# Queries loaded by group of heads, rows of ones written by GpSimd, projections ordered by input block

## The chip, the core and the metric

The kernel runs on one core of a Trainium2 chip. The metric is the device time of one execution in microseconds (us). TensorE (PE in the profile) multiplies matrices; VectorE (DVE), ScalarE (ACT) and GpSimd (POOL) work on data in SBUF, and all but GpSimd on PSUM. SyncE (SP) issues nearly all DMAs here, from one queue. Each engine runs its own list of instructions in order and waits on semaphores for the others.

## The reference, cut to what matters

Two layers run over `x` of 2 x 256 rows of 256 numbers. Both attentions read a context of 2 x 4096 rows.

```
x = x + xattn0(layernorm(x), ctx)    # 16 heads of 16, bias by relative position
x = x + mamba(layernorm(x))          # convolution, 16-state scan, y @ W_out
x = x + rwkv_mix(layernorm(x))       # r * (relu(k)^2 @ W_v)
x = x + xattn1(layernorm(x), ctx, mask)   # softmax(q k / 4, masked) v, then @ Wo
x = x + rwkv_time(layernorm(x))      # scan, (r * wkv) @ out_w
x = x + ffn(layernorm(x))            # quantized up, gate and down
```

## The kernel before

**Stages.** One program runs, in order: keys and values of layer 0 (16 chunks of 512 context rows), attention 0, the Mamba stage "ssm" (the keys and values of layer 1 are made inside its loop), "mix", attention 1, the time-mixing stage "tm" and the feed-forward. A layer norm (`ln_dve`, `ln_pool`, `ln_pe`, `ln_act`) stands before each stage; they are counted 0 to 5, so norm 2 stands before mix and norm 3 before attention 1. In a norm VectorE takes the statistics (L376, L379, L381), GpSimd raises to the power -1/2 (`ln_pool`, L392), VectorE writes the normalized rows `xn` in four instructions (L384), and TensorE transposes them (L398).

**Queries.** q is made on TensorE (L411), split on VectorE into three bf16 parts (L421 to L429), stored to DRAM (`q_store`, L434), and read back by `q_load` (L441) into `Qz`: six DMAs, each to 16 partitions, for all 16 heads (512 bf16 numbers, 1 KB, per head and partition). `at_pe` (L710) waits for all six in attention 1; in layer 0 the wait stands at L1640. In layer 0 SP issues `q_load` in the middle of the loop over context chunks, between stores of keys (L262) and loads of context (L250); in attention 1 it stands behind `q_store` and ahead of further loads of values (L470) and keys (L463).

**Attention.** Heads go in four groups of four; a step is one group and one batch. For each step there are 64 "units": a matmul of queries by 512 keys into a bank (L501) and a maximum over it on VectorE (L587 in layer 1, L581 and L584 in layer 0). In attention 1 all 64 units of the first step run ahead of the loop, then come the scores (L533), exp on ScalarE (L666) and the values (L546). The key tile `Kz` has, under its 96 rows of key parts, three rows of ones (partitions 96 to 98), which meet the row maxima kept in `Qz`. `at_act_ones` (L755) writes them on ScalarE, one head and one batch an instruction. In layer 0 these lie between chunks. For layer 1 the space of `Kz` holds other tiles until `rows_proj` and `mask_done` say that it is free, and `at_act` writes all eight at its start; `at_pe` waits for `at_ones` (L717) before the first scores.

**Projections.** `proj_pe` (L817) multiplies four row tiles by the output weights of ssm (four input blocks), mix (two) and tm (two). Its outer loop goes over row tiles, and it starts when all input blocks are there. `proj_dve` (L825) adds the result to `x` in two instructions, each for two row tiles. The input blocks of ssm are written by L1052, one VectorE instruction for each.

**GpSimd** between ssm and attention 1 runs norm 2, norm 3, and then `wq_pool` (L1241 to L1245), which rounds the weights of the feed-forward.

Of the kernel before, what the change touches and what calls it, by code (L numbers as in the profile page):

```python
# [14 lines left out]
B, T, D = 2, 256, 256  # L15
S = 4096
H, DH = 16, 16
R = B * T
RT = R // 128
KC = D // 128  # L20
# [56 lines left out]
def build(nc, A, out):  # L77
    ctx = ExitStack()
    with ctx:
# [5 lines left out]
        def sem(name):  # L85
            if name not in sems:
                sems[name] = ctx.enter_context(nc.semaphore(name))
            return sems[name]
# [345 lines left out]
                e.dma_start(q_dram[L][part].rearrange("(h p) r -> p h r", h=2), qpart[L][part])\  # L434
                    .then_inc(sem("q_stored"), 16)

        def q_load(e, L):

            e.wait_ge(sem("q_stored"), 3 * 16 * (L + 1))
            for rows, part in enumerate([0, 0, 0, 1, 1, 2]):  # L440
                e.dma_start(Qz[DH * rows:DH * rows + DH, :].rearrange("p (h r) -> p h r", h=H),  # L441
                            q_dram[L][part].rearrange("(h d) r -> d h r", d=DH)).then_inc(sem("q_loaded"), 16)

# [42 lines left out]
        def at_pe_unit(e, L, k, u, bank=None):  # L488
            g, b = divmod(k, 2)
            q, hh, tt, c = unit(u)  # L490
            if u % (UNITS // 4) == 0:
                e.wait_ge(sem(f"at_k{b}{q}"), 48 * (NG * L + g + 1))

            n = UNITS * k + u
            since = (n - DONE) % UNITS if n >= UNITS + DONE else UNITS
            if since == 2:
                e.wait_ge(sem("at_qrows"), at_count(L, k - 1, 2, 2))
            else:
                e.wait_ge(sem("at_seen"), at_count(L, k, UNITS, u + 1 + (since < 2)))
            o = (HG * g + hh) * R + b * T + tt * 128  # L500
            e.matmul(PS[:, unit_bank(k, u) if bank is None else bank, :], Qz[0:ROWS, o:o + 128],  # L501
                     Kz[b][0:ROWS, hh, c * CH:c * CH + CH], start=True, stop=True).then_inc(sem("at_unit"), 1)
# [204 lines left out]
                at_load(e, L, (g, 0), 1)  # L707

        def at_pe(e, L):
            e.wait_ge(sem("q_loaded"), 6 * 16 * (L + 1))  # L710
            if L == 1:
                for u in range(UNITS):
                    at_pe_unit(e, L, 0, u)
            for u in range(DONE):
                at_pe_unit(e, L, 1, u)
            at_pe_rows(e, L, 0)
            e.wait_ge(sem("at_ones"), B * HG * (L + 1))  # L717
            for u in range(DONE, DONE + 2):
                at_pe_unit(e, L, 1, u)
            for i in range(2):  # L720
                at_pe_scores(e, L, 0, i)
            for u in range(DONE + 2, LEAD):
                at_pe_unit(e, L, 1, u)
            for k in range(STEPS):
                at_pe_step(e, L, k)
# [27 lines left out]
        def at_act_ones(e, b, hh):  # L753

            e.activation(Kz[b][ROWS:KROWS, hh, :], onesf[ROWS:KROWS, 0:1].broadcast_to([3, S]), ACT.Identity)\  # L755
                .then_inc(sem("at_ones"), 1)

        def at_act(e, L):
            if L == 1:
                e.wait_ge(sem("rows_proj"), PROJ["ssm"] + RT)  # L760
                e.wait_ge(sem("mask_done"), 16)
                for hh in range(HG):
                    for b in range(B):
                        at_act_ones(e, b, hh)
            at_act_rows(e, L, 0)
            for k in range(STEPS):
                at_act_step(e, L, k)
            at_act_out(e, L, STEPS - 1)
# [45 lines left out]

        PROJ = {"ssm": 0, "mix": RT, "tm": 2 * RT}

        def proj_pe(e, lhs, w, n):  # L817

            for r in range(RT):
                for m_ in range(n):  # L820
                    m = e.matmul(PS[:, 2 + r // 2, (r % 2) * D:(r % 2) * D + D], lhs(m_, r), w[:, m_, :],  # L821
                                 start=(m_ == 0), stop=(m_ == n - 1))
                m.then_inc(sem("rows_proj"), 1)

        def proj_dve(e, name):  # L825
            for rr in range(RT // 2):
# [14 lines left out]
        def ssm_pe(e):  # L841
            e.wait_ge(sem("ln_T"), 4)
            e.wait_ge(sem("ld_mid"), 16 * 5)
            for m_ in range(2 * DC):
                if m_ >= 4:
                    e.wait_ge(sem("ssm_xr"), m_ - 3)
                for k in range(KC):
                    m = e.matmul(PS[:, (2 + m_) % 4, :], win[:, k, m_ * 128:m_ * 128 + 128], xnT[:, k, :],
                                 start=(k == 0), stop=(k == KC - 1))
                m.then_inc(sem("ssm_in"), 1)  # L850

            e.wait_ge(sem("ssm_xr"), 2 * DC)
            e.wait_ge(sem("ssm_xc"), DC)
            for k in range(DC):
                m = e.matmul(PS[:, 2, :], wx[:, k, 0:1].broadcast_to([128, 128]), xc[:, k, :],
                             start=(k == 0), stop=(k == DC - 1))
            m.then_inc(sem("ssm_zps"), 1)
            for k in range(DC):
                m = e.matmul(PS[0:2 * NS, 3, :], wx[:, k, 1:1 + 2 * NS], xc[:, k, :],
                             start=(k == 0), stop=(k == DC - 1))  # L860
            m.then_inc(sem("ssm_bcps"), 1)
            e.wait_ge(sem("ssm_dt"), 1)
            e.wait_ge(sem("ssm_bcp"), 3)
            e.wait_ge(sem("c_dve"), 2)

            for m_ in range(2):
                e.wait_ge(sem("ssm_xcd"), m_ + 1)
                e.matmul(PS[:, m_, :], identf[:, :], xcd[:, m_, :], start=True, stop=False,
                         skip_group_check=True).then_inc(sem(f"ssm_hfree{m_}"), 1)

            def spread_b(n):

                e.wait_ge(sem("ssm_hc"), 4 * n + 4)
                e.wait_ge(sem("ssm_bcopied"), n + 1)
                e.matmul(PS[:, 7, :], bcsel[0:96, bass.ds(n, 1)].broadcast_to([96, 128]), bcp,
                         start=True, stop=True).then_inc(sem("ssm_b"), 1)

            def spread_c(n, more):

                e.wait_ge(sem("ssm_hc"), 4 * n + 8)  # L880
                if more:
                    e.wait_ge(sem("ssm_bcopied"), n + 3)
                e.matmul(PS[:, 7, :], bcsel[0:96, bass.ds(n + NS, 1)].broadcast_to([96, 128]), bcp,
                         start=True, stop=True).then_inc(sem("ssm_c"), 1)

            def y_sum(n):
                for m_ in range(2):
                    e.wait_ge(sem("ssm_hc"), 4 * n + m_ + 9)
                    e.matmul(PS[:, m_, :], identf[:, :], hc[:, m_, :], start=False, stop=True,
                             skip_group_check=True).then_inc(sem(f"ssm_hfree{m_}"), 1)  # L890

            def slot(i, s, more=True):
                n = 2 * i + s
                if more:
                    spread_b(n + 1)
                kv_pe(e, 1, i, s, lambda place: spread_c(n, more) if place == 1 else None)
                y_sum(n)

            spread_b(0)
            ssm_slots(e, slot)  # L900
            e.wait_ge(sem("ssm_yg"), DC)
            proj_pe(e, lambda m_, r: yg[:, m_, r * 128:r * 128 + 128], wout, DC)

        def ssm_act(e):
            for m_ in range(2 * DC):
# [187 lines left out]
        def mix_pe(e):  # L1093
# [9 lines left out]
            for r in range(RT):  # L1103
# [1 line left out]
                    m = e.matmul(PS[:, (5, 7)[r // 2], (r % 2) * D:(r % 2) * D + D], xr[:, c, r * 128:r * 128 + 128],  # L1105
                                 wr[:, c, :], start=(c == 0), stop=(c == KC - 1))
                m.then_inc(sem("mix_rps"), 1)
            e.wait_ge(sem("mix_ka"), 2)
            proj_pe(e, lambda m_, r: ka[:, m_, r * 128:r * 128 + 128], wval, KC)

        def mix_act(e):
            for m_ in range(2):
# [67 lines left out]
        def tm_pe(e):  # L1180
            e.wait_ge(sem("ln_T"), 10)
            e.wait_ge(sem("ld_tm"), 48)
            for w, bank, name in ((wval1, 2, "tm_v"), (wrec1, 4, "tm_r")):
                for m_ in range(2):
                    for c in range(KC):
                        m = e.matmul(PS[:, bank + m_, :], w[:, c, m_ * 128:m_ * 128 + 128], xnT[:, c, :],
                                     start=(c == 0), stop=(c == KC - 1))
                    m.then_inc(sem(name), 1)
            e.wait_ge(sem("tm_w"), 2)
            proj_pe(e, lambda m_, r: t1[:, m_, r * 128:r * 128 + 128], wout1, KC)  # L1190

        def tm_act(e):
            for m_ in range(2):
# [221 lines left out]
        def _(sp):  # L1415
# [3 lines left out]
            for i in range(NCH // 2):  # L1419

                if i == 2:
                    q_load(sp, 0)
                if i == 3:
                    sp.wait_ge(sem("bias_stored"), 16)
                    bias_load_rows(sp, (0, 0), first=True)
# [56 lines left out]
            for j in range(3):  # L1482
                wq_load(sp, j)
            q_store(sp, 1)
            q_load(sp, 1)
            for q in range(4):
                at_load_values(sp, 1, (0, 0), 0, q)
                at_load_keys(sp, 1, (0, 0), 1, q)
            for q in range(4):
                at_load_values(sp, 1, (0, 0), 1, q)  # L1490
            at_load_all(sp, 1)
# [9 lines left out]
        def _(pool):  # L1501
# [14 lines left out]
            ln_pool(pool, 1)  # L1516
            ssm_pool(pool)
            ln_pool(pool, 2)
            ln_pool(pool, 3)
            wq_pool(pool)  # L1520
            ln_pool(pool, 4)
            ln_pool(pool, 5)
# [100 lines left out]
        def _(pe):  # L1623
# [13 lines left out]
            with pe.Fori(1, 4) as i:  # L1637
                for s in range(2):
                    kv_pe(pe, 0, i, s)
            pe.wait_ge(sem("q_loaded"), 6 * 16)  # L1640
            for i in range(4, 8):
                for s in range(2):
                    kv_pe(pe, 0, i, s, early_units(at_pe_unit, pe, i, s, (0, 2, 4, 6, 8)))
# [111 lines left out]
```

## Time and profile before

| | |
|---|---|
| Time, median of 3 runs | 1411.46 us (1409.7 to 1416.26) |
| Profiled execution, its own time | 1413.51 us |
| Its span | 1411.7 us |
| PE busy | 1253.6 us (89%) |
| DVE busy | 1024.8 us (73%) |
| ACT busy | 927.0 us (66%) |
| POOL busy | 203.0 us (14%) |
| DMA, mean | 114 GB/s |
| Longest chain, by engine | PE 64%, DVE 13%, issue 12%, ACT 6% |

[...] Only waits on the chain count. The span lies 1.8 us below the execution's own time.

### The profile page before, as it was taken

How to read it: one execution, taken by the hardware profiler on the slowest of the kernel's cores; microseconds unless marked ns; L12 is line 12 of the kernel's file. 1: busy time of each engine (PE TensorE's matmuls, PEld its weight loads, DVE VectorE, ACT ScalarE, POOL GpSimd, SP SyncE). 2: the span in 40 equal slices, each digit the busy share in tenths (PEclk: the TensorE clock that was granted, in tenths of full speed). 3: DMA queues.
4: the chain of work that ended last, by engine and by line, in shares of the span. 5: the costliest groups of instructions: out<-in, count | busy, mean ns of one | idle time of the engine just before them, and what ended most of it. 6: DMA issues, size and time to landing. Idle time of an engine off the chain costs nothing.

```text
span 1411.7 us, 25663 instructions
## 1 busy us (share of the span) xinstructions
PE 1253.6 (89%) x8952; PEld 649.6 (46%) x8952; DVE 1024.8 (73%) x2276; ACT 927.0 (66%) x1203; POOL 203.0 (14%) x183
## 2 busy tenths in 40 slices
PE   7759999999999999789998539999999999998745
PEld 3436544444444445345555311445444444443523
DVE  3318799999999951479998449778778778763256
ACT  2317757667766775267664190999999999999304
POOL 2212200000000000069995040000000000000000
PEclk9979989999999999999999755999999999999976
DMA  4998785455545310127776874144343443300000
GB/s 150 216 250 275 246 206 115 96 124 114 129 93 114 62 63 31 37 84 244 250 259 196 205 115 104 36 88 81 73 92 69 85 84 70 62 22 2 1 0 15
DMA packets 100683, 160.97 MB, mean 114 GB/s; under 512 B 8496, under 2 KB 57136, under 8 KB 100064
## 3 DMA queue, kind: packets, MB, share of 16 engines
q1 hardware_dynamic: 99088, 158.13, 45.4%
q10 hardware_dynamic: 1488, 1.42, 0.4%
q8 instruction: 67, 1.10, 0.3%
q14 instruction: 40, 0.33, 0.1%
HBM read 114.34 MB, written 45.18 MB: 113 GB/s over the span
## 4 chain that ended last, share of the span: by engine, by line
PE 64%; DVE 13%; issue 12%; ACT 6%; POOL 2%; DMA 1%; DVEq 1%; SPq 1%; POOLq 0%; ACTq 0%
PE PS L546 17%; PE PS L501 16%; PE PS L533 15%; PE PS L525 4%; PE PS L274 3%; ACT Pz L666 2%; PE PS L283 2%; DVE Vz L1031 2%; DVE OT L1039 2%; DVE Kz L1031 1%; DMA Pz<-in_ctxT 1%; ACT Pz L664 1%; PE PS L791 1%; PE PS L821 1%; PE PS L785 1%
## 5 line engine op out<-in xcount | busy, mean ns | idle before, releaser
L666 ACT ACTIVATE Pz<-PS 128x1024 f32<-128x1024 f32 x488 | 483.2, 1018 | 110.9 <-PE PS L533 108.4
L587 DVE CUSTOM_DVE_ANT_0 Pz<-PS,Tz 128x512 bf16<-128x512 f32 x512 | 334.4, 689 | 88.0 <-PE PS L501 83.2
L501 PE MATMUL PS<-Kz,Qz 96*128 96x512 bf16 x1024 | 365.9, 401 | 31.6 <-issue 21.2
L533 PE MATMUL PS<-Qz,Kz 99*128 99x256 bf16 x2048 | 313.1, 274 | 5.1 <-ACT Pz L664 3.0
L584 DVE TENSOR_REDUCE mx<-PS 128x1 f32<-128x512 f32 x448 | 289.6, 687 | 13.8 <-PE PS L501 13.2
L546 PE MATMUL PS<-Pz,Vz 128*17 128x256 f32 x4096 | 271.4, 383 | 0.2
L533 PEld LDWEIGHTS PS<-Qz,Kz 99*128 99x128 bf16 x2048 | 192.9, 98 | 129.5 <-ACT Pz L664 10.4
L501 PEld LDWEIGHTS PS<-Kz,Qz 96*128 96x128 bf16 x1024 | 99.4, 98 | 196.8 <-DVE mx L587 78.6
L546 PEld LDWEIGHTS PS<-Pz,Vz 128*17 128x17 f32 x4096 | 94.1, 97 | 132.0 <-issue 63.4
L670 ACT ACTIVATE PS<-Tz 128x512 f32<-128x512 bf16 x240 | 144.3, 601 | 7.6
L525 PE MATMUL PS<-Tz,identb 128*128 128x512 bf16 x272 | 104.8, 385 | 8.7 <-ACT Pz L666 8.5
L352 POOL TENSOR_TENSOR Pz<-Pz 128x512 bf16<-128x512 f32 x64 | 79.1, 1246 | 145.4 <-ACT Pz L314 145.2
L392 POOL TENSOR_TENSOR rstd<-vare,nhalf 128x4 f32<-128x4 f32 x6 | 6.1, 1013 | 590.7 <-DVE vare L381 590.7
L274 PE MATMUL PS<-Pz,Vz 128*128 128x512 f32 x128 | 64.0, 624 | 21.6 <-DMA Pz<-in_ctxT 15.2
L331 DVE TENSOR_TENSOR Pz<-PS,Pz 128x512 f32<-128x512 f32 x32 | 21.9, 688 | 58.3 <-ACT Pz L299 58.3
L283 PE MATMUL PS<-Kz,Pz 128*128 128x256 f32 x256 | 62.0, 385 | 2.5 <-ACT Pz L309 1.4
L299 ACT ACTIVATE Pz<-PS 128x512 bf16<-128x512 f32 x32 | 19.1, 597 | 67.0 <-DMA k_parts<-Pz 34.2
L937 ACT ACTIVATE PS<-Kz,acoef 128x510 f32<-128x510 f32 x64 | 42.8, 686 | 29.7 <-DVE Kz L1031 16.3
L283 PE MATMUL PS<-Vz,Pz 128*128 128x256 f32 x256 | 61.5, 383 | 0.7 <-ACT Pz L309 0.6
L274 PE MATMUL PS<-Pz,Kz 128*128 128x512 f32 x128 | 61.9, 606 | 0.0
L283 PEld LDWEIGHTS PS<-Kz,Pz 128*128 128x128 f32 x256 | 47.5, 190 | 28.3 <-ACT Pz L309 14.9
L581 DVE CUSTOM_DVE_ANT_0 Tz<-PS,Tz 128x512 bf16<-128x512 f32 x64 | 43.9, 686 | 19.3 <-PE PS L501 18.3
(218 smaller groups left out, 1211.1 us busy)
## 6 DMA issues: line engine op xcount, KB each, us to landing
k_parts<-Pz SPq DMA_DIRECT2D x192, 128.0 KB
Kz<-k_parts SPq DMA_DIRECT2D x64, 384.0 KB, 4.8
v_ones<-Pz SPq DMA_DIRECT2D x32, 544.0 KB, 4.9
Vz<-v_ones SPq DMA_DIRECT2D x64, 272.0 KB, 6.0
Pz<-in_ctxT SPq DMA_DIRECT2D x32, 512.0 KB, 5.8
Kz<-k_parts SPq DMA_DIRECT2D x64, 256.0 KB, 5.5
Kz<-k_parts SPq DMA_DIRECT2D x64, 128.0 KB, 5.9
Kz<-in_mask_pieces SPq DMA_DIRECT2D x16, 512.0 KB, 5.8
```

The source lines that it names most:

```text
L274: m = e.matmul(PS[:, 4 + half, :], wk[L][:, k, half * 128:half * 128 + 128], ctxb(s)[:, k, :], start=(k == 0), stop=(k == KC - 1))
L283: m = e.matmul(PS[:, 6, st * D:st * D + D], ctxb(s)[:, k, t * 128:t * 128 + 128], wv[L][:, k, :], start=(k == 0), stop=(k == KC - 1))
L352: e.tensor_tensor(kb(s, half, 2), kres(half), kb(s, half, 1), ALU.subtract)\
L501: e.matmul(PS[:, unit_bank(k, u) if bank is None else bank, :], Qz[0:ROWS, o:o + 128], Kz[b][0:ROWS, hh, c * CH:c * CH + CH], start=True, ...
L525: e.matmul(PS[:, bank, :].rearrange("p (h t) -> p h t", h=2), identb[:, :], maskTs[:, i:i + 1, :].broadcast_to([128, 2, T]), start=True, s ...
L533: m = e.matmul(PS[:, bank, o:o + T], Kz[b][0:KROWS, hh, i * 128:i * 128 + 128], Qz[0:KROWS, q:q + T], start=(L == 0), stop=True, skip_grou ...
L546: m = e.matmul(PS[32 * hh:32 * hh + VW, 6, 0:T], Vz[:, b, o:o + VW], probs(i)[:, hh * T:hh * T + T], start=(i == 0), stop=(i == NT - 1), s ...
L581: e.tensor_tensor_reduce(bjunk[:, u % 3, :], ps, bias_rows[:, hh, o:o + CH][:, ::-1], 1.0, LOWEST, ALU.add, ALU.max, to).then_inc(sem("at_ ...
L584: e.tensor_reduce(to, ps, AX.X, ALU.max).then_inc(sem("at_seen"), 1)
L587: e.tensor_tensor_reduce(junk[:, u % 3, :], ps, masks[:, tt, c * CH:c * CH + CH], 1.0, LOWEST, ALU.add, ALU.max, to).then_inc(sem("at_seen ...
L666: m = e.activation(probs(i), PS[:, 2 * (i % 2):2 * (i % 2) + 2, :].rearrange("p a n -> p (a n)"), ACT.Exp)
L670: e.activation(PS[:, 2 * (i % 2) + 1, :].rearrange("p (h t) -> p h t", h=2), maskTs[:, i + 2:i + 3, :].broadcast_to([128, 2, T]), ACT.Iden ...
```

## The change

`q_load` takes one group of heads: six DMAs of a quarter of the size, on a semaphore of the group. Layer 0 issues all four groups where the one load stood. Attention 1 issues group 0 there, and groups 1 to 3 behind the loads of keys for batch 1. The first unit of each group waits for its own group. The eight ScalarE instructions for the ones of layer 1 become two GpSimd memsets, one for each batch, the first behind norm 2, the second behind norm 3. `proj_pe` goes over input blocks outside and row tiles inside, and waits for each input block by itself.

```
-        def q_load(e, L):
+        def q_load(e, L, g):
             e.wait_ge(sem("q_stored"), 3 * 16 * (L + 1))
             for rows, part in enumerate([0, 0, 0, 1, 1, 2]):
-                e.dma_start(Qz[DH * rows:DH * rows + DH, :].rearrange("p (h r) -> p h r", h=H),
-                            q_dram[L][part].rearrange("(h d) r -> d h r", d=DH)).then_inc(sem("q_loaded"), 16)
+                to = Qz[DH * rows:DH * rows + DH, HG * R * g:HG * R * g + HG * R].rearrange("p (h r) -> p h r", h=HG)
+                of = q_dram[L][part, HG * DH * g:HG * DH * g + HG * DH, :].rearrange("(h d) r -> d h r", d=DH)
+                e.dma_start(to, of).then_inc(sem(f"q_loaded{g}"), 16)
...
+            if b == 0 and u == 0:
+                e.wait_ge(sem(f"q_loaded{g}"), 6 * 16 * (L + 1))
...
-            e.wait_ge(sem("q_loaded"), 6 * 16 * (L + 1))
...
+        def at_pool_ones(e, b):
+            e.wait_ge(sem("rows_proj"), PROJ["ssm"] + RT)
+            e.wait_ge(sem("mask_done"), 16)
+            e.wait_ge(sem("ln_rstd"), 3 + b)
+            e.memset(Kz[b][ROWS:KROWS, :, :], 1.0).then_inc(sem("at_ones"), HG)
+            e.wait_ge(sem("at_ones"), B * HG + HG * (b + 1))
+
         def at_act(e, L):
-            if L == 1:
-                e.wait_ge(sem("rows_proj"), PROJ["ssm"] + RT)
-                e.wait_ge(sem("mask_done"), 16)
-                for hh in range(HG):
-                    for b in range(B):
-                        at_act_ones(e, b, hh)
...
-        def proj_pe(e, lhs, w, n):
-            for r in range(RT):
-                for m_ in range(n):
+        def proj_pe(e, lhs, w, n, ready, count):
+            for m_ in range(n):
+                e.wait_ge(sem(ready), count + m_ + 1)
+                for r in range(RT):
                     m = e.matmul(PS[:, 2 + r // 2, (r % 2) * D:(r % 2) * D + D], lhs(m_, r), w[:, m_, :],
-                                 start=(m_ == 0), stop=(m_ == n - 1))
-                m.then_inc(sem("rows_proj"), 1)
+                                 start=(m_ == 0 and r % 2 == 0), stop=(m_ == n - 1), skip_group_check=True)
+                    if m_ == n - 1:
+                        m.then_inc(sem("rows_proj"), 1)
...
             ln_pool(pool, 2)
+            at_pool_ones(pool, 0)
             ln_pool(pool, 3)
+            at_pool_ones(pool, 1)
             wq_pool(pool)
```

GpSimd's list from norm 2 on, before (L392 is `ln_pool`, L1241 to L1245 is `wq_pool`):

```order
L392 TENSOR_TENSOR rstd<-vare,nhalf 128x4 x2
L1241 ISA
L1241 TENSOR_SCALAR OT<-OT,fsc 128x2048
L1243 TENSOR_SCALAR OT<-OT 128x2048
L1245 TENSOR_SCALAR Tz<-OT 128x2048
```

The same place after the change (L765 is the memset in `at_pool_ones`):

```order
L392 TENSOR_TENSOR rstd<-vare,nhalf 128x4
L765 MEMSET Kz 3x16384
L392 TENSOR_TENSOR rstd<-vare,nhalf 128x4
L765 MEMSET Kz 3x16384
L1244 ISA
L1244 TENSOR_SCALAR OT<-OT,fsc 128x2048
```

Each norm's power is now followed by a memset of 16384 elements on each of three partitions.

SP's list at the head of attention 1, before (L434 stores queries, L441 loads them, L463 loads keys, L470 values):

```order
L434 DMA q_parts<-Qz 128x2x512 x3
L441 DMA Qz<-q_parts 16x16x512 x6
L470 DMA Vz<-v_ones 128x544
L463 DMA Kz<-k_parts 48x4x1024
L463 DMA Kz<-k_parts 32x4x1024
L463 DMA Kz<-k_parts 16x4x1024
```

After, with the end of the loads of keys (L443 is the load of queries, L464 of keys, L471 of values):

```order
L434 DMA q_parts<-Qz 128x2x512 x3
L443 DMA Qz<-q_parts 16x4x512 x6
L471 DMA Vz<-v_ones 128x544
...
L464 DMA Kz<-k_parts 32x4x1024
L464 DMA Kz<-k_parts 16x4x1024
L443 DMA Qz<-q_parts 16x4x512 x18
L471 DMA Vz<-v_ones 128x544 x4
```

Six quarter-size loads stand where the six full ones stood, and the other 18 have gone behind the keys of batch 1.

## Rows read from the trace of the kernel before

**Rows 1.** The chain that ended last, ssm to attention 1: start us, us, what.

```profile
782.64 1.03 POOL rstd L392
783.70 0.42 DVE xn L384
...
825.75 14.59 issue
```

**Rows 2.** Timeline, head of attention 1: start us, us, engine line.

```profile
817.89 28.14 ACT L755 ACTIVATE Kz<-onesf 3x4096 bf16<-3x4096 f32 x8
...
825.46 2.78 SPq L441 DMA_DIRECT2D Qz<-q_parts  x6
...
882.10 1.20 ACT L640 ACTIVATE Qz<-PS 3x512 bf16<-3x512 f32 x2 [36.07 <-PE PS L512]
```

**Rows 3.** DMA issues, count, KB each, us to landing: first, sixth query load there.

```profile
Qz<-q_parts SPq DMA_DIRECT2D x1, 256.0 KB, 4.3
...
Qz<-q_parts SPq DMA_DIRECT2D x1, 256.0 KB, 12.3
```

**Rows 4.** Four 64 KB loads to 16 partitions each: timeline, then DMA issues.

```profile
569.90 1.73 SPq L1461 DMA_DIRECT2D wo_pad<-in_wo  x4
...
wo_pad<-in_wo SPq DMA_DIRECT2D x4, 64.0 KB, 2.3
```

**Rows 5.** SP's timeline around the query load of layer 0.

```profile
55.71 4.28 SPq L441 DMA_DIRECT2D Qz<-q_parts  x6
...
61.49 0.42 SPq L250 DMA_DIRECT2D Pz<-in_ctxT  x1
61.96 12.21 SPq L262 DMA_DIRECT2D k_parts<-Pz  x6
```

**Rows 6.** The chain there; windows: PE, PEld, DVE, ACT, POOL, clock, DMA share, GB/s.

```profile
61.49 16.97 DMA Pz<-in_ctxT
...
62.00:72.30 10.30, 1.37 (x7) 0.86 (x5) 1.45 (x3) 1.08 (x2) 2.26 (x2) 0.67 1.14 131
```

**Rows 7.** Timeline around the projections of ssm, mix and tm.

```profile
766.25 1.27 DVE L1052 TENSOR_TENSOR Kz<-PS,Qz 128x512 f32<-128x512 f32 x2
767.30 1.26 POOL L979 TENSOR_TENSOR Tz<-Tz,OT 128x512 f32<-128x512 f32 x1
767.45 2.26 DVE L1052 TENSOR_TENSOR Kz<-Tz,Qz 128x512 f32<-128x512 f32 x2
...
769.77 10.02 PE L821 MATMUL PS<-Kz 128*128 128x256 f32 x32 [4.93 <-DVE Kz L1052]
...
800.87 3.62 PE L821 MATMUL PS<-Pz,Qz 128*128 128x256 f32 x16
...
1360.18 6.61 PE L821 MATMUL PS<-Kz 128*128 128x256 f32 x16 [5.67 <-DVE Kz L1219]
```

**Rows 8.** Window of 1 us there: PE, PEld, DVE, ACT, POOL, clock, DMA, GB/s.

```profile
768.00:769.00 1.00, 0.00 (x0) 0.00 (x0) 1.00 (x1) 0.00 (x0) 0.56 (x1) 0.87 0.19 32
```

**Rows 9.** Timeline of DVE and POOL where both are busy, two places.

```profile
47.87 2.27 POOL L352 TENSOR_TENSOR Pz<-Pz 128x512 bf16<-128x512 f32 x2 [4.62 <-ACT Pz L314]
49.15 1.03 DVE L1582 CAST bcsel<-bcself 96x32 bf16<-96x32 f32 x1
...
621.75 2.72 POOL L352 TENSOR_TENSOR Pz<-Pz 128x512 bf16<-128x512 f32 x2
...
623.38 1.64 DVE L1066 TENSOR_SCALAR Tz<-Kz 128x1024 int32 x1
```

**Rows 10.** Lines by source: duration ns min/median/max, first and last start us.

```profile
L1066 DVE TENSOR_SCALAR Tz<-Kz x16: 679/680/1641, 623.4 to 765.6; 128x1024 int32 x14, 128x1024 bf16<-128x1024 int32 x2
L384 DVE TENSOR_SCALAR xn<-x,mv,rstd x24: 404/407/415, 8.1 to 1371.7; 128x256 f32<-128x256 f32 x24
L1609 DVE TENSOR_TENSOR x<-x,Pz x4: 418/418/419, 823.2 to 824.2; 128x256 f32<-128x256 f32 x4
L1506 POOL MEMSET onesf<- x1: 205/205/205, 2.3 to 2.3; 128x128 f32 x1
L1507 POOL MEMSET wo_pad<- x1: 955/955/955, 2.4 to 2.4; 128x1024 f32 x1
```

More of the change, by code:

```diff
@@ L900, in ssm_pe @@
             ssm_slots(e, slot)
-            e.wait_ge(sem("ssm_yg"), DC)
-            proj_pe(e, lambda m_, r: yg[:, m_, r * 128:r * 128 + 128], wout, DC)
+            proj_pe(e, lambda m_, r: yg[:, m_, r * 128:r * 128 + 128], wout, DC, "ssm_yg", 0)
         def ssm_act(e):
@@ L1107, in mix_pe @@
                 m.then_inc(sem("mix_rps"), 1)
-            e.wait_ge(sem("mix_ka"), 2)
-            proj_pe(e, lambda m_, r: ka[:, m_, r * 128:r * 128 + 128], wval, KC)
+            proj_pe(e, lambda m_, r: ka[:, m_, r * 128:r * 128 + 128], wval, KC, "mix_ka", 0)
         def mix_act(e):
@@ L1188, in tm_pe @@
                     m.then_inc(sem(name), 1)
-            e.wait_ge(sem("tm_w"), 2)
-            proj_pe(e, lambda m_, r: t1[:, m_, r * 128:r * 128 + 128], wout1, KC)
+            proj_pe(e, lambda m_, r: t1[:, m_, r * 128:r * 128 + 128], wout1, KC, "tm_w", 0)
         def tm_act(e):
@@ L1421, in _ @@
                 if i == 2:
-                    q_load(sp, 0)
+                    for g in range(NG):
+                        q_load(sp, 0, g)
                 if i == 3:
@@ L1484, in _ @@
             q_store(sp, 1)
-            q_load(sp, 1)
+            q_load(sp, 1, 0)
             for q in range(4):
@@ L1488, in _ @@
                 at_load_keys(sp, 1, (0, 0), 1, q)
+            for g in range(1, NG):
+                q_load(sp, 1, g)
             for q in range(4):
@@ L1639, in _ @@
                     kv_pe(pe, 0, i, s)
-            pe.wait_ge(sem("q_loaded"), 6 * 16)
             for i in range(4, 8):
```

## The prediction

> **What bounds the kernel now.** I read the engines' busy shares first (TensorE 89%), then the chain that ended last, and then the timeline where the edits lie. Two thirds of the chain are TensorE's, in the two attentions, whose inner loops the change leaves alone. It touches three seams. Between ssm and attention 1 the chain has no slack: VectorE's four gating multiplies, the projection, norm 2, mix, norm 3, the queries. Behind them come 14.59 us in which nothing on the chain computes [rows 1]; TensorE waits there for the queries' loads, and VectorE for TensorE. In layer 0 the chain passes through a context load that takes 16.97 us [rows 6]. So the questions are how long the new GpSimd work holds VectorE at norms 2 and 3, what the smaller query loads save at the head of attention 1, and what they cost in layer 0.
>
> **Queries in attention 1.** The six loads are issued from 825.46 to 828.24 [rows 2]. The first lands 4.3 us after its issue, at 829.8; the sixth, issued at about 827.8, 12.3 us later, at 840.1 [rows 3]. That is 10.3 us for five loads, 2.07 us for 256 KB to 16 partitions. What is left of the first one's 4.3 us is 2.2 us of latency. If the time goes with the bytes, a load of 64 KB takes 0.52 us. Then the six of group 0 land at 825.46 + 2.2 + 6 x 0.52 = 830.8; the last issue gives 827.8 + 2.2 + 0.5 = 830.5. TensorE starts 840.1 - 830.8 = **9.3 us** earlier. The nearest rows for a small load are the four of 64 KB for `wo_pad`: issued in 1.73 us, each landed after 2.3 us, so 0.43 us each or less [rows 4]. Ends: 8 us if each load costs 0.25 us more, 10 us if latency is lower. The keys for these units were loaded ahead of the queries' stores. VectorE then works through 64 units; the keys of batch 1 are still issued directly behind the queries, now with less in front. The other 18 loads, 9.3 us of transfer, stand ahead only of values for the second step, which starts some 45 us later, so they cost nothing; if that cover were gone they would cost those 9.3 us.
>
> **Queries in layer 0.** SP now issues 24 loads instead of six. The last ones of the six take 0.49 us each, so 18 more take 8.8 us of SP's time. But SP has that time: behind the context load it takes 12.21 us to issue six stores of keys, 2 us each against 0.49, because the DMA queue is full [rows 5]. The transfers are saturated (share 1.14 at 131 GB/s), and the bytes and their order stay the same [rows 6]. The chain's context load is issued at 70.3 instead of 61.5, still 8 us before it landed (78.46). Ends: 0 if the DMA engines never starve, and 8.8 us if SP becomes the bound. The full queue is the nearer row; I take **+1 us** for the overhead of 18 more loads. The wait moved from L1640 into the first unit, at 104 us; the queries landed by about 73, so it is free.
>
> **Projections.** In ssm VectorE finishes its four blocks at about 766.9, 767.5, 769.1 and 769.7; TensorE starts at 769.77 and takes 10.02 us [rows 7]. Its clock fell from full to half inside the microsecond from 768, some four idle microseconds after its last matmul (769.8 less the 4.93 idle: 764.8) [rows 7, 8]. Now it starts at 766.9. With the clock still full a matmul of this shape goes at the pace of mix, 3.47 us for 16 (start to start of the next group), 0.217 us, so 32 of them take 6.9 us; VectorE's blocks come fast enough, and the end is at 773.8 instead of 779.8: **-5.9 us**. If the clock drops all the same, the end moves only by the earlier start, -2.9 us. The two adds on VectorE come out as before: the first pair is ready one block's half (four matmuls, 0.9 us) before the second, and an add takes 0.69. In mix TensorE is busy with the other matmuls until 801.04, when both blocks are there, so **0**. In tm the first block is ready 0.6 to 0.7 us before the second and TensorE runs at half clock for 6.61 us [rows 7]: **-0.7 us**; up to -3 if it were early enough for the full clock.
>
> **Ones on GpSimd: what leaves.** ScalarE's eight instructions (28.14 us) end at 846.0, and ScalarE is next wanted at 882.1, after 36.07 idle us [rows 2]. Even with attention 1 starting 9.3 us earlier they would be off the chain. So taking them away gives **0**.
>
> **What comes.** Two memsets of 16384 elements a partition. Two rows show a GpSimd memset: 128 elements in 205 ns, 1024 in 955 ns [rows 10]; (955 - 205) / 896 = 0.837 ns an element, so 16384 take 0.1 + 13.7 = **13.8 us** each. That is f32; if bf16 goes in pairs, 7 us. GpSimd itself has the time: norm 3's power is 25 us behind norm 2's, and the weights' rounding comes 15 us behind norm 3's. The place is what matters. The memset waits for the very semaphore that releases VectorE's four writes of `xn` (L384 starts 0.04 us after the power's end [rows 1]).
>
> Does a running GpSimd instruction stop VectorE? At 49.15 a cast of 32 elements took 1.03 us: it ended at 50.18, when GpSimd's second L352 ended [rows 9]. At 623.38 the conversion L1066 took 1.64 us against 0.68 usually [rows 9, 10]; GpSimd's pair ended at 624.47, and L1066 0.55 us later, its own working time. There GpSimd's second instruction had itself been waiting and got in between two VectorE instructions that stood back to back. The gating multiply at 767.45 was stretched the same way by L979 [rows 7]. L1066 handles 1024 elements in 0.68 us, more than one a nanosecond. [...] Hence I expect the first L384 to pass, the memset to take its turn, and the second L384 to wait until it ends: 13.7 us on the chain at norm 2 and again at norm 3, **+27.4 us**. All GpSimd rows above both read and write, and none shows a pure write. Bounds: 0 and 27.6.
>
> [...]
>
> **The sum.** -9.3 + 1 - 5.9 - 0.7 + 27.4 = **+12.5 us**, so 1426.0 for the profiled execution (1413.51). That one lies 2 us above the median; against 1411.46 it is **1424.0**.
>
> **The rivals.**
> *No exclusion (not slower).* A memset only writes, and VectorE passes it. Then 27.4 falls away: -14.9 us, **1396.6**. For it: no row has a pure write beside VectorE. [...] It decides at the first L384 of norm 2. 24%.
> *The memset gets in only behind all four L384.* They end at 785.1; the memset holds until 798.9, and the next two-wide instruction, L1073 at 787.2, starts 11.6 us late. At norm 3 it holds until 824.8 (times of before), and the cast L424, at 819.4 before, waits 5.4 us. Sum -14.9 + 17.0 = +2.1, **1413.6**. Against it: the row at 623.38, where the waiting GpSimd instruction got in. 11%.
> *bf16 pairs.* The memsets take 7 us each: +13.9 - 14.9 = -1.0, **1410.5**. Against it: none of the GpSimd rows I have is faster for bf16. 9%.
> *Layer 0 bound by SP.* The forecast with +8.8 in place of 1: **1431.8**. 5%.
> *Small loads cost as much as large ones.* At 2.07 us each the six of group 0 land no earlier, and 18 more in layer 0 cost 37 us; the change would not do what it says: 1424 + 9.3 + 36 = 1469. The four loads of 64 KB in 1.73 us speak against it. 2%.
>
> **How the numbers follow.** The forecast has 49%. The range must take in no exclusion (24%) below: 1396.6, less 1.5 us for the clock in tm and the spread of runs, 1395. Above, the forecast with the clock dropping in ssm (+3) and a slower layer 0 (+2) and the same spread gives 1430. What lies outside is the SP-bound case, the small loads and the edges, under 2 in 10. A measurement of this kernel can tell about 0.5% (7 us) from no change. The forecast and the last two rivals are slower by more, 56%, of which 3 go to holds that come out short: 0.53. Within 0.5%: 11 + 9 and those 3, 0.23. Faster: 0.24. The likeliest case by itself spans 1417 to 1430.
>
> **What would show it.** GpSimd: two MEMSET rows of 13.8 us behind the powers of norms 2 and 3. VectorE: one L384 in each of these norms of 14 us. The longest gap at the head of attention 1: about 5 us instead of 14.6. The ssm projection: start some 2.9 us earlier against its norm, at full clock. Layer 0: the first attention unit at 104 to 106 us. I am wrong if L384 stays at 0.4 us (no exclusion), if L1073 is the long one (GpSimd gets in late), if MEMSET is not 13.8 us, or if the idle time of TensorE near 65 to 78 us grows.

## The result, and the profile after

The changed kernel takes 1426.01 us (median of 5 runs, 1424.68 to 1427.28). The kernel before takes 1415.26 us in its five runs (1409.7 to 1417.2). The ratio is 1.008, with a 95% interval of 1.0062 to 1.0098: slower by 0.8%, 10.8 us between the medians. The profiled execution took 1426.34 us against 1413.51, 12.8 us more.

GpSimd's timeline behind ssm (start us, us, engine line; in square brackets the idle time before and what ended it) answers [rows 1] and the memset rows in [rows 10]:

```profile
776.75 1.02 POOL L392 TENSOR_TENSOR rstd<-vare,nhalf 128x4 f32<-128x4 f32 x1 [8.44 <-DVE vare L381]
777.92 13.75 POOL L765 MEMSET Kz<- 3x16384 bf16 x1
815.73 1.01 POOL L392 TENSOR_TENSOR rstd<-vare,nhalf 128x4 f32<-128x4 f32 x1 [24.07 <-DVE vare L381]
816.89 13.75 POOL L765 MEMSET Kz<- 3x16384 bf16 x1
```

VectorE's timeline at norm 2, and its line for all norms (ns min/median/max), against [rows 10]:

```profile
777.81 14.01 DVE L384 TENSOR_SCALAR xn<-x,mv,rstd 128x256 f32<-128x256 f32 x1 [1.13 <-POOL rstd L392]
...
L384 DVE TENSOR_SCALAR xn<-x,mv,rstd x24: 395/408/14007, 8.4 to 1382.9; 128x256 f32<-128x256 f32 x24
```

A write of `xn` that took 0.4 us takes 14.01 us, and ends at 791.82, 0.15 us behind the end of the memset. The chain that ended last goes through it twice:

```profile
776.75 1.03 POOL rstd L392
777.81 14.02 DVE xn L384
791.87 2.31 PE PS L398 x8
...
815.74 1.01 POOL rstd L392
816.78 14.02 DVE xn L384
830.84 2.31 PE PS L398 x8
```

The head of attention 1, against [rows 2, 3]: SP's and VectorE's timelines, then two DMA rows (count, KB each, median us to landing), of the six loads of group 0 and of the 24 of layer 0.

```profile
847.55 2.67 SPq L443 DMA_DIRECT2D Qz<-q_parts  x6
...
Qz<-q_parts SPq DMA_DIRECT2D x6, 64.0 KB, 2.2
...
Qz<-q_parts SPq DMA_DIRECT2D x24, 64.0 KB, 2.3
```

The first unit's matmul starts at 852.28, 4.7 us behind the first load's issue; before it was 14.9 us. Layer 0, against [rows 5, 6]: SP's timeline, the piece at which the chain leaves SP, and a window of before and one of after over the same stretch.

```profile
56.16 12.74 SPq L443 DMA_DIRECT2D Qz<-q_parts  x24
69.02 1.31 SPq L464 DMA_DIRECT2D Kz<-k_parts  x3
70.37 0.42 SPq L250 DMA_DIRECT2D Pz<-in_ctxT  x1
70.85 4.24 SPq L262 DMA_DIRECT2D k_parts<-Pz  x6
...
87.19 13.12 DMA Pz<-in_ctxT
```
```profile
60.00:70.00 10.00, 3.30 (x12) 1.67 (x10) 1.92 (x4) 2.40 (x5) 2.26 (x2) 0.78 1.15 128
```
```profile
60.00:70.00 10.00, 3.60 (x12) 1.82 (x10) 2.14 (x4) 2.50 (x6) 2.27 (x2) 0.93 0.53 152
```

The 8.8 us of extra issues are there, and the six stores behind them take 4.24 us instead of 12.21. In that stretch more is moved (152 GB/s instead of 128) at a DMA share of 0.53 instead of 1.15, so the high share of before did not mean that the transfers ran at their limit. The chain of work that ended last now runs through all 24 issues and on through SP's list to 87.19; before it left SP at 61.49 for the context load of 16.97 us. So SP does bound this stretch now, and it still pays nothing: the matmul that waited for that context load starts at 77.37 instead of 78.57.

The projection of ssm, against [rows 7, 8]: TensorE's timeline, and a window (its granted clock, 1.00 where it is full, is the third number from the right).

```profile
766.72 7.17 PE L826 MATMUL PS<-Kz 128*128 128x256 f32 x32 [2.14 <-DVE Kz L1057]
...
769.00:772.00 3.00, 3.00 (x16) 2.64 (x14) 0.46 (x1) 0.00 (x0) 0.00 (x0) 1.00 0.71 235
```

Put together by stages, from the same landmarks of both traces (norm n means the start of its L392):

| Stretch | before | after | difference |
|---|---|---|---|
| start to norm 1 | 572.80 | 572.44 | -0.4 |
| norm 1 to norm 2 (ssm) | 209.84 | 204.31 | -5.5 |
| norm 2 to norm 3 (mix) | 25.97 | 38.98 | +13.0 |
| norm 3 to first query load | 16.85 | 31.82 | +15.0 |
| first query load to first maximum | 15.66 | 5.51 | -10.2 |
| first maximum to norm 4 (attention 1) | 500.09 | 501.36 | +1.3 |
| norm 4 to norm 5 (tm) | 28.44 | 26.47 | -2.0 |
| norm 5 to end (feed-forward) | 42.05 | 43.71 | +1.7 |
| sum | 1411.7 | 1424.6 | +12.9 |

### The profile page after: what moved, and what is told of

Same layout as the page of the kernel before. It is cut to its first block, busy times and chain, and to the rows that moved or that the text cites. A ratio compares the mean times of both kernels' runs of the same rounds, so it can differ in the third digit from the quotient of the medians.

```text
span 1424.6 us, 25696 instructions
## 1 busy us (share of the span) xinstructions
PE 1254.0 (88%) x8951; PEld 650.0 (46%) x8952; DVE 1052.0 (74%) x2276; ACT 899.1 (63%) x1195; POOL 230.9 (16%) x185
## 4 chain that ended last, share of the span: by engine, by line
PE 64%; DVE 14%; issue 8%; ACT 6%; SPq 3%; DMA 2%; POOL 1%; DVEq 1%; POOLq 0%; ACTq 0%
PE PS L549 17%; PE PS L504 16%; PE PS L536 15%; PE PS L528 4%; PE PS L274 3%; PE PS L283 2%; ACT Pz L669 2%; DVE xn L384 2%; DVE Vz L1036 2%; DVE OT L1044 1%; DVE Kz L1036 1%; SPq L262 1%; ACT Pz L667 1%; PE PS L795 1%; SPq L443 1%
## 5 line engine op out<-in xcount | busy, mean ns | idle before, releaser
L392 POOL TENSOR_TENSOR rstd<-vare,nhalf 128x4 f32<-128x4 f32 x6 | 6.1, 1014 | 573.5 <-DVE vare L381 573.5
L403 ACT ACTIVATE xnT<-PS 128x512 f32<-128x512 f32 x5 | 3.0, 598 | 105.8 <-PE PS L398 105.8
L942 ACT ACTIVATE PS<-Kz,acoef 128x510 f32<-128x510 f32 x64 | 42.8, 687 | 29.8 <-DVE Kz L1036 16.3
```

What stands on the lines that cost most here:

```text
L942: e.activation(v3(abar[m_])[:, :, 1:T], v3(dt)[:, :, 1:T], ACT.Exp, scale=acoef[:, bass.ds(n * DC + m_, 1)]).then_inc(sem("ssm_abar"), 1)
```

## Experiments

The theory: a running GpSimd memset holds back every two-wide VectorE instruction, for as long as it runs, and nothing else. Two-wide is a name by time: for 1024 elements from SBUF the cast L424, which is called so, takes 0.69 us and L426, with two inputs, 1.23 us (before). Its first rival is that the norms became longer for another reason (GpSimd's new order, ScalarE, a fixed delay at a memset); its second that VectorE cannot write SBUF at all beside a GpSimd write. The changed kernel is the base unless said otherwise.

**Ones on ScalarE again** (e1).

```
+            if L == 1:
+                e.wait_ge(sem("rows_proj"), PROJ["ssm"] + RT)
+                e.wait_ge(sem("mask_done"), 16)
+                for hh in range(HG):
+                    for b in range(B):
+                        at_act_ones(e, b, hh)
...
-            at_pool_ones(pool, 0)
...
-            at_pool_ones(pool, 1)
```

> The changed kernel with the ones of layer 1 written by ScalarE again; the queries by group and the projections by input block stay. Theory (a running GpSimd memset holds back VectorE's two-wide instructions): the 2 x 13.6 us at norms 2 and 3 are the memsets' alone, so every L384 is back at 0.4 us and the time is 1426.0 - 27.2 = 1399 us, some 1.1% below the kernel before (1415). Rival 1 (the longer norms come from the new order of GpSimd's list or of the projections): L384 stays long or the time stays above 1410. Rival 2 (ScalarE's ones, 28 us, come onto the chain now that attention 1 starts earlier): a gap before the first scores, ScalarE's idle time there under 5 us; the theory expects some 35 us of it.

Measured: 1397.8 us (1397.5 to 1398.2), 0.988 of the kernel before (0.9863 to 0.9901). L384 is back, and ScalarE is still idle for 27.2 us before it is wanted (L384 by source; ScalarE's timeline):

```profile
L384 DVE TENSOR_SCALAR xn<-x,mv,rstd x24: 405/408/414, 8.3 to 1354.8; 128x256 f32<-128x256 f32 x24
...
865.81 1.20 ACT L643 ACTIVATE Qz<-PS 3x512 bf16<-3x512 f32 x2 [27.20 <-PE PS L515]
```

The expectation had some 35 us of idle time there; the ones end at 838.6 and stay off the chain all the same. So the whole loss is the memsets' (28.2 us between the two kernels' medians, of which the two holds are 27.2), and the other edits gain 1.2%. This kernel beats both.

**Only the ones on GpSimd** (e2), the kernel before with nothing else changed:

```
             ln_pool(pool, 2)
+            at_pool_ones(pool, 0)
             ln_pool(pool, 3)
+            at_pool_ones(pool, 1)
```

> The kernel before with only the ones of layer 1 moved to GpSimd, at the same two places. Theory: two L384 of 14.0 us, +27.2 us, so 1442 us against 1415, about 1.9% slower; nothing of it is hidden by the queries, because they start later by as much. Rival (part of the 27 us falls into the old gap of 14.6 us at the head of attention 1, which in the kernel before waits for transfers): less than +20 us. The theory holds that the gap stays 14.6 us because the transfers only start when the queries are made.

Measured: 1442.76 us, 1.0201 of the kernel before (1.0179 to 1.0222), with an L384 of 14.006 us at most. From the first query load (852.29) to the first maximum (868.61) it is 16.3 us, against 15.7 before. Nothing of the delay fell into the gap: the gap waits for a transfer, which itself starts later (first load issued at 852.29, before at 825.46).

**Memsets of half the size** (e3), ScalarE writing the other two heads:

```
-            e.memset(Kz[b][ROWS:KROWS, :, :], 1.0).then_inc(sem("at_ones"), HG)
+            e.memset(Kz[b][ROWS:KROWS, 0:2, :], 1.0).then_inc(sem("at_pool_ones"), 1)
```

> The changed kernel with half of each memset: GpSimd writes the ones of two of the four heads of each batch (8192 elements), ScalarE the others. Theory: the hold is as long as the memset, 0.1 + 8192 x 0.837 ns = 6.95 us, so L384 takes about 7.2 us twice and the time is 1426.0 - 13.7 = 1412.3. Rival (a fixed delay, such as a drain of GpSimd or a reload, of which the length does not matter): L384 stays at 14 us and the time at 1426.

Measured: 1411.58 us (0.9982 of before, 0.9971 to 0.9994). The memset and the held write, by source:

```profile
L767 POOL MEMSET Kz<- x2: 6919/6920/6920, 778.1 to 810.3; 3x8192 bf16 x2
...
L384 DVE TENSOR_SCALAR xn<-x,mv,rstd x24: 395/406/7180, 8.4 to 1369.7; 128x256 f32<-128x256 f32 x24
```

Half the elements, half the memset, half the hold (7.18 against 14.01 us), half the loss (14.4 us under the changed kernel's median, where no memset gives 28.2). A fixed delay is ruled out.

**The norm's writes from two SBUF inputs** (e4): the changed kernel with L384 as a scalar_tensor_tensor that reads `x` and, spread over the row, `rstd`, in all six norms.

```
-                e.tensor_scalar(xn[:, r, :], x[:, r, :], mv[:, r, 0:1], rstd[:, r:r + 1], ALU.subtract, ALU.mult)\
+                e.scalar_tensor_tensor(out=xn[:, r, :], in0=x[:, r, :], scalar=mv[:, r, 0:1],
+                                       in1=rstd[:, r:r + 1].broadcast_to([128, D]), op0=ALU.subtract, op1=ALU.mult)\
```

> [...] Theory (only two-wide instructions wait for a memset, and one that reads two inputs does not, as GpSimd only writes): all L384 take some 0.45 us beside a running memset; the wait moves to the next two-wide instruction: at norm 2 to L1078 (3.5 us after the norm's writes begin, so some 10 us long), at norm 3 to the first cast of the queries (L424), which comes 9 to 10 us behind, so some 4 us. Sum -27.2 + 10 + 4, and 6 norms x 4 x 0.03: about 1413. Rival (VectorE cannot write SBUF at all while GpSimd writes): one L384 stays at 14 us and the time at 1426.

Measured: 1412.74 us (0.9988, 0.9975 to 1.0002). VectorE's timeline at norm 2, GpSimd's memset there, and VectorE's timeline behind norm 3, where the memset runs from 815.16 to 828.91:

```profile
778.86 1.67 DVE L384 SCALAR_TENSOR_TENSOR xn<-x,mv,rstd 128x256 f32<-128x256 f32 x4 [1.13 <-POOL rstd L393]
781.96 0.69 DVE L389 COPY xnT<-PS 128x512 f32<-128x512 f32 x1 [1.42 <-PE PS L399]
782.68 10.32 DVE L1079 TENSOR_SCALAR Vz<-xnT,cols 128x512 f32<-128x512 f32 x1
...
778.97 13.75 POOL L766 MEMSET Kz<- 3x16384 bf16 x1
...
822.39 0.75 DVE L422 TENSOR_SCALAR Pz<-PS,cols 128x512 f32<-128x512 f32 x1 [3.56 <-PE PS L412]
824.11 0.75 DVE L422 TENSOR_SCALAR Pz<-PS,cols 128x512 f32<-128x512 f32 x1 [0.97 <-PE PS L412]
824.90 4.56 DVE L425 CAST Qz<-Pz 128x1024 bf16<-128x1024 f32 x1
```

This decides between the theory and its second rival. Four writes of `xn` and a copy out of PSUM, all into SBUF, pass beside the memset at their usual pace (0.48 us for each write in all six norms, 0.69 for the copy). The next two-wide instruction, an untouched line in another stage, is the one held now, until 0.3 us behind the memset's end. Both instructions come where the expectation put them, 10.3 and 4.6 us long. Nor is it the kind of instruction that counts: L422 is a tensor-scalar like L1079, but it reads from PSUM, and both pass in their usual 0.75 us. That the held ones are two-wide is read from their usual times: from SBUF a tensor-scalar of 512 elements takes 0.48 us and a cast of 1024 takes 0.69, from PSUM a tensor-scalar of 512 takes 0.75 and a copy of 512 takes 0.69. A GpSimd instruction that reads did stretch one with two SBUF inputs: in the trace of before the first multiply of the pair at 767.45 (L1052) takes 1.66 us beside L979, and the second, behind L979's end, 0.68 [rows 7]. Beside the memset each such write of `xn` takes 0.48 us.

**Memsets behind the queries** (e5), where VectorE issues almost nothing two-wide:

```
             ln_pool(pool, 2)
-            at_pool_ones(pool, 0)
             ln_pool(pool, 3)
+            at_pool_ones(pool, 0)
             at_pool_ones(pool, 1)
...
-            e.wait_ge(sem("ln_rstd"), 3 + b)
+            e.wait_ge(sem("q_part"), 6)
```

> The changed kernel with both memsets moved behind the queries' third part (they wait for VectorE's last cast of the queries), ahead of the rounding of the weights. Theory (the length of the memset is harmless where VectorE issues nothing two-wide): the 27.5 us of memset lie beside VectorE's adds of two SBUF inputs and its 64 masked maxima, which keep 0.42 and 0.61 us each; all L384 at 0.4 us; 1398 us, as with the ones on ScalarE. The rounding ends some 27 us later, near the casts of the row maxima, which may wait 2 us: up to 1400. Rival (any VectorE instruction with two inputs or with a large write waits): the maxima or the adds stretch over 27 us and the time is 1410 or more.

Measured: 1397.84 us (0.9888, 0.9868 to 0.9908), as with the ones on ScalarE. GpSimd's timeline, and VectorE's groups inside that stretch (count, busy us, mean ns):

```profile
816.98 27.60 POOL L765 MEMSET Kz<- 3x16384 bf16 x2 [13.81 <-DVE Qz L429]
...
L590 DVE CUSTOM_DVE_ANT_0 Pz<-PS,Tz 128x512 bf16<-128x512 f32 x34 | 20.9, 686 | 5.1 <-PE PS L504 5.1
...
L1617 DVE TENSOR_TENSOR x<-x,Pz 128x256 f32<-128x256 f32 x4 | 1.4, 418 | 0.0
```

The same 27.5 us of memset cost nothing here. The adds with two SBUF inputs take 418 ns, as in [rows 10], the maxima 686 (before: 689 on the mean of all). Work on GpSimd is not dear as such; the place beside two-wide VectorE work was.

**Memsets behind the four writes of the norm** (e6), which is a rival of the prediction by itself:

```
-            e.wait_ge(sem("ln_rstd"), 3 + b)
+            e.wait_ge(sem("ln_norm"), RT * (3 + b))
```

> The changed kernel with each memset waiting for the four writes of xn of its norm. Theory: L384 back at 0.4 us; the memset runs from 1.4 us behind the norm's power for 13.75 us, so at norm 2 L1078 is held some 11.6 us and at norm 3 the cast L424 some 5.4 us: 1397.8 + 17 = 1415 us. This is the second rival of the prediction, at its own price (1413.6 for the prediction's sum). Rival (only the norm is sensitive): 1398.

Measured: 1415.29 us (1.0001, 0.999 to 1.0013). VectorE's timeline behind norm 2 and behind norm 3:

```profile
780.21 12.03 DVE L1078 TENSOR_SCALAR Vz<-xnT,cols 128x512 f32<-128x512 f32 x1
...
824.72 5.88 DVE L424 CAST Qz<-Pz 128x1024 bf16<-128x1024 f32 x1
```

Without a memset they take 0.48 and 0.69 us, so they are held 11.6 and 5.2 us. The price of this rival was about right (+2.1 us forecast, +0.5 between the medians, 1415.29 and 1414.77), its condition was not met in the changed kernel.

**Only the queries by group** (e7): the kernel before with `q_load` and its waits changed.

```
-            e.wait_ge(sem("q_loaded"), 6 * 16 * (L + 1))
...
+            if b == 0 and u == 0:
+                e.wait_ge(sem(f"q_loaded{g}"), 6 * 16 * (L + 1))
```

> The kernel before with only the queries loaded by group. Theory: the gap between the first query load and the first unit of attention 1 falls from 14.9 to 4.8 us, layer 0 gives 0.4 us: 1414 - 10.4 = 1403.6. Rival (the gain comes from the shorter queue for keys and values as well, or is given back by the 18 loads later): the first step's 64 units or the second step show a gap; 1408 or more.

Measured: 1402.94 us (0.9919, 0.9902 to 0.9936). From the first load (825.31) to the first maximum (830.71) it is 5.4 us instead of 15.7, and the rest of attention 1 is 500.05 us instead of 500.09: nothing is given back. The start to norm 1 takes 573.07 us, 0.3 more than before; in seven traces of this study with the small loads it lies between 571.2 and 573.1, so layer 0 pays nothing that can be told.

**Only the projections by input block** (e8): the kernel before with `proj_pe` and its callers changed.

```
-            e.wait_ge(sem("ssm_yg"), DC)
-            proj_pe(e, lambda m_, r: yg[:, m_, r * 128:r * 128 + 128], wout, DC)
+            proj_pe(e, lambda m_, r: yg[:, m_, r * 128:r * 128 + 128], wout, DC, "ssm_yg", 0)
```

> The kernel before with only the projections by input block. Theory: norm 2 starts 5.9 us earlier, 3 us by the earlier start and 3 us because TensorE keeps the full clock; mix gives nothing; tm gives 0.7 us and up to 2 more by the clock, of which some may be given back in the feed-forward when the clock drops there: 1414 - 6.5 = 1407.5. Rival (the clock drops all the same): 1414 - 3.6 = 1410.4.

Measured: 1410.21 us (1405.63 to 1415.0 in 12 runs), 0.9973 (0.996 to 0.9986). That is 3.8 us less than before (2.0 to 5.7), as the rival has it; the theory's 6.5 lies outside. The profiled execution (1407.51 us) comes near the theory's number by luck: its trace shows the rival's mechanism. TensorE's timeline, then two windows with the clock.

```profile
765.13 8.86 PE L822 MATMUL PS<-Kz 128*128 128x256 f32 x32 [2.14 <-DVE Kz L1053]
...
766.00:768.00 2.00, 2.00 (x8) 1.65 (x7) 1.87 (x2) 0.00 (x0) 0.72 (x1) 0.64 0.28 72
768.00:770.00 2.00, 2.00 (x6) 1.55 (x6) 0.00 (x0) 0.00 (x0) 0.00 (x0) 0.51 0.51 157
```

Here the clock fell for about 3 us although TensorE had been idle for only 2.14 us and was busy again, and the projection took 8.86 us; in the changed kernel the same 2.14 us of idle time left it at full clock (1.00 from 766.7 to 773.9) and it took 7.17. So this trace gains 3.9 us in ssm (205.95 against 209.84), and the changed kernel's 5.5. Another 1.9 us of its lead come from the start to norm 1 (570.91 against 572.80), which the edit does not touch. The earlier start is certain (2.7 us against norm 1); the last 1.7 us come and go with the clock. Of the eight traces here with the new order five show 7.17 us (the changed kernel, e1, e3, e5, e6) and three 8.86 (e4, e8, e9).

In tm the new order gives almost nothing in the end. Its stage is 2.0 us shorter here (26.41 against 28.44), but the feed-forward behind it is 1.6 us longer (43.62 against 42.05), as it is in all eight traces with the new order (43.6 to 44.1; with the old one 42.05, 42.09 in e7 and 42.8 in e2): TensorE's clock stays at half for longer there (0.50 from 12.9 to 14.9 us behind norm 5, where before it was 0.72 from 12.4 to 14.4). Tm and the feed-forward together take 70.03 us against 70.49.

**Queries in halves** (e9): e1 with six loads of 128 KB (eight heads), then six more.

```
-                to = Qz[DH * rows:DH * rows + DH, HG * R * g:HG * R * g + HG * R].rearrange("p (h r) -> p h r", h=HG)
+                to = Qz[DH * rows:DH * rows + DH, 8 * R * g:8 * R * g + 8 * R].rearrange("p (h r) -> p h r", h=8)
...
-            for g in range(1, NG):
-                q_load(sp, 1, g)
+            q_load(sp, 1, 1)
```

> The kernel with the ones on ScalarE, the projections by input block, and the queries loaded in two halves of eight heads (six loads of 128 KB, then six later) where the changed kernel has quarters (six of 64 KB, then 18). It asks why quarter loads land 2.2 us after their issue, one by one, where 0.52 us of transfer each, taken from the full loads, would have made the sixth land 5.3 us after the first issue. Theory A (time goes with the bytes, 2.07 us for 256 KB): the sixth load of 128 KB lands 2.2 + 6 x 1.03 = 8.4 us after the first issue and the first unit's maximum starts 9 us after it; 1398 + 3.7 = 1401.5 us. Theory B (a load of 16 heads is dearer by the byte than a smaller one; loads of up to 128 KB are done at SP's pace of 0.47 us): the sixth lands 4.7 us after the first issue, the maximum starts at 5.4 to 6 us; 1398 us. In layer 0 neither moves the chain by over 1 us.

Measured: 1399.31 us (0.9894, 0.9875 to 0.9913). SP's timeline, the first load's DMA row, then the chain's piece for the sixth, and VectorE's first maximum:

```profile
818.52 2.69 SPq L443 DMA_DIRECT2D Qz<-q_parts  x6
...
Qz<-q_parts SPq DMA_DIRECT2D x1, 128.0 KB, 3.0
...
820.78 5.67 DMA Qz<-q_parts
...
827.47 0.69 DVE L590 CUSTOM_DVE_ANT_0 Pz<-PS,Tz 128x512 bf16<-128x512 f32 x1 [8.68 <-PE PS L504]
```

The first lands at 821.5, the sixth at 826.45: 0.99 us each, half of the 2.07 of [rows 3]. The maximum starts 8.95 us after the first issue, as theory A has it. Time goes with the bytes down to 128 KB; a quarter load would by that take 0.5 us, and SP issues one every 0.47, so the quarters are done about as fast as they are issued. Of the 3.5 us lost against e1 at this place the median shows 1.5. In the two traces the stretch from norm 3 to the first load differs by 1.3 us the other way, where the query projection (L411) took 6.70 us in e1 at a clock of 0.55 and 5.38 here at 0.68. Other stretches differ both ways by up to 1.9 us as well, so the 1.5 is not a measure of this edit alone.

## Why the prediction was right, point by point

The prediction was 1424.0 in 1395 to 1430, slower; the measured median is 1426.0. By the medians of the result the change is +10.8 us where +12.5 was forecast. The likeliest mechanism is the one that acted, and e1 to e6 show it from six sides. That the parts of the profiled pair also sum to within 0.4 us (+12.9 in the traces) is partly luck: some +3.8 us by the clock that were not in the sum cancel some -3.4 us of errors inside it.

- **Memsets, 13.8 us each.** 13.75. The 0.837 ns an element from two f32 rows held for bf16; the rival of bf16 pairs falls.
- **The hold, 13.7 us at each norm.** 13.6 (14.01 against 0.41). That the first L384 passes and the second waits was wrong: the first one waits, though its row begins 0.11 us before the memset's. The sum is the same.
- **Why it holds.** The 27.4 us of the sum need L384 to be among the instructions that wait. That was the author's estimate, from 0.407 us against 0.418 for an add of as many elements; no run shows how many elements L384 handles at a time. What the runs show in its place is the hold, 13.6 us at each norm, and in e4 that L384 with two SBUF inputs passes at 0.48 us, that L1079 waits instead, 10.32 us, and that a tensor-scalar reading PSUM passes at 0.75.
- **No exclusion, 24%.** It gave -14.9 us; the kernel without the hold (e1) measures -16.2 (1397.8 against 1413.97). The effects outside the hold were therefore sized well as a sum; what failed in this rival is its condition.
- **Queries in attention 1, -9.3 us.** -10.2. The mis-sized term is the landing of the sixth load: the prediction put 0.52 us of transfer for each of six behind 2.2 us of latency, while a small load lands 2.1 to 2.3 us after its issue, transfer included, and they follow at SP's 0.47 us. So the sixth landed 4.5 us behind the first issue, at 852.04, and not 5.3.
- **Queries in layer 0, +1 us.** -0.4, inside the spread between executions. The stores behind the loads gave 8.0 of the 8.8 us back. The prediction read the DMA share of 1.14 as saturated transfers; with small loads the same stretch moved more (152 GB/s against 128), so that reading was wrong. That a full queue was what made SP's stores slow was the author's estimate; the traces show their 12.21 and 4.24 us, not the queue. The rival "layer 0 bound by SP" was met in its condition, as the chain shows, and not in its price of 8.8 us.
- **Projections, -5.9 and -0.7 us.** -5.5 in ssm in this trace, -3.9 where the clock falls (0.50 from 767 to 769 in e8), which the prediction named as the other case (-2.9) and left out of the sum; by e8's twelve runs -3.8 us in all. The 32 matmuls at full clock took 7.17 us, not 6.9. In tm -2.0, of which more than the forecast 0.7 is clock (the projection took 5.23 us at 0.70 and 6.61 at 0.55 before), and 1.6 of it is given back in the feed-forward (e8), which the sum did not have.
- **Not in the sum.** Three matrix stretches ran longer by the clock: the query projection (L411, 6.72 us at a clock of 0.55 against 5.35 at 0.69), the sums of the softmax (5.14 us at L783 and 0.70 against 3.75 at L779 and 1.00 before) and the feed-forward (+1.7, at 0.60 against 0.66), +4.4 us together, against -0.6 in mix (0.79 against 0.77). The first two come and go between the traces (with the new projections L411 takes 6.7 to 6.8 us in three and 5.2 to 5.6 in five; the sums take 5.16 in e1 and 3.75 in e5); the feed-forward's comes with the new order in tm. Together they make up for what the queries of both layers and tm gained beyond the forecast.
- **The base.** The median of before was 1411.46 in three runs and is 1415.26 in five. The sum was made on the profiled execution: 1413.5 + 12.5 = 1426.0 against 1426.3. The forecast of 1424.0 took the lower of the two medians, and lies 2 us below the result for that.

## What to carry to other kernels

Before moving work to GpSimd because it has time, look at what VectorE issues while it would run: a fill that nobody waits for still stopped every two-wide VectorE instruction that met it here (tensor-scalars and casts from SBUF to SBUF) until its end, and one on the critical chain paid all of it (L384, 14.01 us instead of 0.41, twice). Move it beside two-input or PSUM-reading VectorE work, as in e5 (adds 0.42 us, maxima 0.69, as without it), make it shorter, as in e3, or leave it on ScalarE, as in e1. Cutting it into short pieces, between which VectorE might pass, was not tested. And split a load so that what the first consumer needs lands first: here that was worth 0.8% alone.

## What the runs showed of the hardware that was not expected

- Starting first in the trace does not mean passing first: L384 began at 777.81, the memset at 777.92, and L384 was held 13.6 us, alike at both norms and in both other kernels with this order (e2, and e3 with its shorter memset).
- The TensorE clock fell while TensorE was at work: in e8 after 2.14 us of idle time, and in the changed kernel at 1331 to 1335 inside the sums of the softmax, which therefore took 1.4 us more. Windows of the changed kernel there (the clock is the third number from the right):

```profile
1329.00:1331.00 2.00, 1.56 (x14) 1.56 (x15) 0.00 (x0) 0.38 (x1) 0.00 (x0) 1.00 0.00 0
1331.00:1333.00 2.00, 2.00 (x14) 2.00 (x13) 0.00 (x0) 0.00 (x0) 0.00 (x0) 0.63 0.00 0
1333.00:1335.00 2.00, 1.57 (x8) 1.48 (x7) 0.32 (x1) 0.00 (x0) 0.00 (x0) 0.50 0.00 0
```

- The DMA share of queued loads says little about the work in them: 1.15 at 128 GB/s with full query loads, 1.14 at 169 GB/s with halves, 0.53 at 152 GB/s with quarters (60 to 70 us, layer 0), for the same query bytes to the same partitions. Whether packets that wait count as busy was not tested.
